# The low part of a weight chunk in two VectorE products of 512 words in place of one of 1024

**Trace summary.** The page is one execution under the profiler, slowest core; times in us unless marked ns, Lnnn a source line. Parts: engine busy times, 40 slices in busy tenths (PEclk is TensorE's granted clock), DMA queues, the critical chain, the costliest instruction groups (busy, mean ns, idle before and its releaser), DMA issues.

```text
span 1448.3 us, 25388 instructions
## 1 busy us (share of the span) xinstructions
PE 1362.2 (94%) x8774; PEld 835.6 (58%) x8774; DVE 1164.5 (80%) x1633; ACT 1004.6 (69%) x2000; POOL 921.4 (64%) x762
## 2 busy tenths in 40 slices
PE   4957999999899999999998689999999999999999
PEld 3545747887388865888476534444444444436887
DVE  7888928997199955999289579999999999994565
ACT  6337727886288845888275559999999999984333
POOL 4136667888787888888886077777776777662000
PEclk9859999999999999999999899999999999999999
DMA  9438486459636866584613489898888898894321
GB/s 341 152 118 304 125 284 203 115 186 357 217 91 216 283 225 198 177 288 113 194 26 98 149 286 301 296 297 299 301 298 293 298 300 296 294 289 154 138 88 59
DMA packets 91607, 316.60 MB, mean 219 GB/s; under 512 B 23754, under 2 KB 25988, under 8 KB 80859
## 3 DMA queue, kind: packets, MB, share of 16 engines
q1 hardware_dynamic: 45832, 202.57, 37.4%
q0 software_dynamic: 45648, 112.41, 28.2%
HBM read 378.96 MB, written 77.16 MB: 315 GB/s over the span
## 4 chain that ended last, share of the span: by engine, by line
PE 64%; POOL 13%; DVE 9%; DMA 7%; issue 5%; ACT 1%; SPq 0%; DVEq 0%; POOLq 0%; ACTq 0%
PE pair L1609 22%; PE pair L1750 10%; POOL sorted_edges L1921 9%; PE pair L1769 6%; PE pair L1766 5%; PE pair L1646 3%; PE pair L1860 3%; PE pair L1871 3%; PE pair L1715 3%; DMA arena<-node_table,arena 3%; DVE arena L1052 2%; PE pair L1663 2%; PE pair L1600 1%; POOL pair_rows L1911 1%; PE pair L1814 1%
## 5 line engine op out<-in xcount | busy, mean ns | idle before, releaser
L1921 POOL DMA_INDIRECT sorted_edges<-arena x320 | 472.8, 1477 | 107.7 <-issue 99.9
L909 DVE TENSOR_TENSOR weights_hl<-arena,weights_hl 128x1024 fp32r<-128x1024 f32 x342 | 405.4, 1223 | 62.1 <-ACT weights_hl L1240 58.9
L1954 POOL DMA_INDIRECT arena<-node_table,arena x352 | 336.8, 957 | 165.2 <-issue 78.9
L1240 ACT ACTIVATE weights_hl<-arena 128x1024 fp32r<-128x1024 f32 x342 | 351.8, 1059 | 46.5 <-PE pair L1609 46.3
L1609 PE MATMUL pair<-weights_hl,rows_hl 128*128 128x512 f32 x1368 | 326.1, 395 | 4.2 <-ACT weights_hl L1240 3.0
L1052 DVE TENSOR_TENSOR arena<-pair,arena 128x768 f32<-128x768 f32 x352 | 318.6, 946 | 0.0
L1609 PEld LDWEIGHTS pair<-weights_hl,rows_hl 128*128 128x128 f32 x1368 | 251.8, 189 | 69.8 <-DVE weights_hl L909 10.4
L1750 PE MATMUL pair<-arena 64*128 64x512 f32 x704 | 193.8, 638 | 10.9 <-DVE arena L1052 7.6
L1609 PE MATMUL pair<-weights_hl,hidden_hl 128*128 128x512 f32 x684 | 165.7, 395 | 0.0
L1401 ACT ACTIVATE arena<-arena 128x32 f32<-128x32 bf16 x704 | 157.8, 314 | 1.7 <-DVE arena L1020 1.7
L1609 PEld LDWEIGHTS pair<-weights_hl,hidden_hl 128*128 128x128 f32 x684 | 124.9, 188 | 25.6
(11 more groups left out here) (287 smaller groups left out, 1535.9 us busy)
## 6 DMA issues: line engine op xcount, KB each, us to landing
arena<-in_w SPq DMA_DIRECT2D x73, 2048.0 KB, 9.0
arena<-in_w SPq DMA_DIRECT2D x85, 1024.0 KB, 9.3
sums<-arena SPq DMA_DIRECT2D x88, 512.0 KB, 6.5
other_down<-in_w SPq DMA_DIRECT2D x8, 1024.0 KB, 11.7
arena<-in_v SPq DMA_DIRECT2D x16, 512.0 KB, 4.4
pair_rows<-arena SPq DMA_DIRECT2D x1, 5934.0 KB, 26.4
arena<-pair_rows SPq DMA_DIRECT2D x23, 256.0 KB, 3.5
arena<-node_table,arena POOLq DMA_INDIRECT x352, 4.4
```

The lines of the kernel that those rows point to most:

```text
L909: v.tensor_tensor(out=part[s][:, 1], in0=by_chunk(n)[4], in1=part[s][:, 0].bitcast(F32), op=ALU.subtract).then_inc(v_low, 1)
L1240: a.activation(out=part[s][:, 0], in_=cols, func=ACT.Copy).then_inc(a_high, 1)
L1921: g.indirect_dma_start(out=sorted_edges, out_offset=bass.IndirectOffsetOnAxis(ap=slot_i[:, j:j + 1], axis=0), in_=er[:, j, :], in_offset=N ...
L1954: g.indirect_dma_start(out=row, out_offset=None, in_=table, in_offset=bass.IndirectOffsetOnAxis(ap=senders[:, i:i + 1], axis=0)).then_inc( ...
```

**Old kernel.**

| what | value |
|---|---|
| median of 3 runs | 1454.73 us (1453.85 to 1455.74) |
| profiled execution | 1450.26 us, span 1448.3 us |
| granted TensorE clock, mean over the span | 0.976 |
| PE busy | 1362.2 us, 94% of the span |
| DVE busy | 1164.5 us, 80% |
| ACT busy | 1004.6 us, 69% |
| POOL busy | 921.4 us, 64% |
| L909, the low part: VectorE busy | 405.4 us, 342 instructions |
| chain that ended last | PE 64%, POOL 13%, DVE 9%, DMA 7%, issue 5% |
| of it, the matmuls of split chunks (L1609) | 22% |
| of it, the scatters of edge records (L1921) | 9% |

**Reference program.**

```python
def _L0_ffn_ref(x, gate_w, w1, w3, w2):
    ...
    gate_logits = xf @ gate_w.T
    weights, indices = jax.lax.top_k(gate_logits, TOP_K)
    weights = jax.nn.softmax(weights, axis=-1)
    combine = jnp.zeros((N, E), dtype=xf.dtype).at[jnp.arange(N)[:, None], indices].add(weights)
    out = jnp.zeros_like(xf)
    for e in range(E):
        h = jax.nn.silu(xf @ w1[e].T) * (xf @ w3[e].T)
        y = h @ w2[e].T
        out = out + combine[:, e:e + 1] * y
    return out.reshape(B, T, D)
...
    x = x + _L0_gnn_ref(_layernorm(x, axis=-1), edge_index_t)
    x = x + _L0_ffn_ref(_layernorm(x, axis=-1)[None], ...)[0]
    x = x + _L1_gnn_ref(_layernorm(x, axis=-1), edge_attr_4, edge_attr_8, edge_index, ...)
    x = x + _L1_ffn_ref(_layernorm(x, axis=-1)[None], ...)[0]
```

**Modification.** The instruction that makes the low part of a chunk, 128x1024 words, becomes two, one for the columns 0 to 511 and one for the columns 512 to 1023. Both stand behind the same waits, and the semaphore `v_low` is raised once, by the second. Nothing else is changed.

```diff
                 v.wait_ge(a_high, n + 1)
                 if n >= NW3:
                     v.wait_ge(*used((n - NW3) // NCH, (n - NW3) % NCH))
-                v.tensor_tensor(out=part[s][:, 1], in0=by_chunk(n)[4], in1=part[s][:, 0].bitcast(F32),
-                                op=ALU.subtract).then_inc(v_low, 1)
+                for cols in (slice(0, 512), slice(512, 1024)):
+                    low = v.tensor_tensor(out=part[s][:, 1, cols], in0=by_chunk(n)[4][:, cols],
+                                          in1=part[s][:, 0, cols].bitcast(F32), op=ALU.subtract)
+                low.then_inc(v_low, 1)
```

**Effect.** Run time stayed within half a per cent, up by 0.34%.

The kernel takes 1460.38 us after the change (1456.94 to 1462.51, 11 runs) and 1454.73 us before (1451.8 to 1461.4, 11 runs). The ratio is 1.0034, with a 95% interval of 1.0019 to 1.0050: slower, by 2.8 to 7.3 us. The profiled execution after took 1460.38 us with a span of 1458.4 us; the one before is one of the quickest of its kernel, so the two traces stand 10.1 us apart, while the medians stand 5.65 us apart.

What follows compares the result with a forecast made beforehand. The prediction took TensorE's matmuls to bound the expert tiles, VectorE close behind. Late low parts cost about 0.3 us a tile over some 13 tiles, about 4 us on 1454.7, giving 1458.5 us, range 1453.5 to 1468.

Steps and rivals of the forecast that it cites:

- slower as the likelier side: Whole kernel: chance 0.54 for slower, 0.42 for within 0.2%, 0.04 for faster by over 0.2%.
- The size of one instruction: VectorE's low products: two of 512 words cost 1.20 us against 1.13, so 0.07 us a chunk, 23 us in all.
- The delay of a tile: Weight load behind a block's two products: 0.13 us late, up to three times a tile, 0.2 to 0.4 us a tile.
- The part that is swallowed at the end: End of experts: GpSimd's add at 790.06 follows the 782.51 scaling, swallowing about 7 us; some 13 tiles count.
- The prediction's sum of 4 us: Expert stage: 13 tiles times 0.3 us of delay reach the end, about 4 us added to the kernel.
- The other side: Expert stage: matmuls have work queued, VectorE's 1.3 us idle a tile absorbs all, kernel stays at 1454.7 us; within 0.2%: 0.42.

Runs made afterwards that it cites:

- the two traces of before: Two profiled executions of the kernel before, no edit: the first of 1450.26 us, the second from a follow-up run that took 1454.3 us.
- the larger set of runs of before: The kernel before, no edit, timed again in the same job as the follow-up kernels: 1453.0 us.

**Why the prediction held, and where its steps missed.**

The prediction gave 1458.5 us, a range of 1453.5 to 1468 us, and slower as the likelier side; measured were 1460.38 us and a ratio of 1.0034. The range and the direction held, and so did the kind of cause: an added instruction's fixed part in front of a low part that TensorE waits for. Two of its terms were too small, and that the time came out within 2 us of its sum is in part luck: less of the loss reached these medians than the traces show.

**The cause.** The kernel became slower because the low parts for which TensorE waits come later, by the added instructions that stand in front of them: 0.52 us in each of 19 tiles. TensorE multiplies with a chunk in three passes; the second reads the low part, and the third stands behind it. Three buffers turn, so ScalarE can make the high part of a chunk only when TensorE is done with the one three before; VectorE then makes the low part, and TensorE waits for it. At some chunks of a tile VectorE stands idle for ScalarE and so starts each time from TensorE's own progress; what VectorE does from there to the next low part that TensorE waits for is on this loop. With two products for just the nine chunks on it (2, 5, 6, 9, 10, 13, 14, 15 and 16 of 0 to 17) the kernel took 1460.64 us, 1.0047 times the kernel before, and a tile 27.05 us, against 27.09 with all 18 halved and 26.57 before. With two products for the nine others it took 1453.25 us, 0.9994 times, and a tile 26.57 us. The same 171 added instructions make nearly all of a tile's loss or none of it. And with all 18 halved but the first half signalled by itself, so that TensorE starts on it early, a tile took 26.45 us: VectorE had the same instructions, and only the lateness was gone.

**The size of one instruction.** The prediction put an added instruction at 0.07 us, from products whose starts stood 0.60 us (512 words) and 1.13 us (1024 words) apart. Right: VectorE's busy time rose by 21.6 us for 342 of them, 0.063 us each. That no signal stands between the halves of a chunk saves nothing: four halves in a row take 2.49 us after the change and 2.48 us with a signal behind each, so that their starts are 0.60 us apart either way ((2.49 - 0.68) / 3). The Trainium skill, page "VectorE: DVE Perf Modes", section "The TRN2 errata — SBUF-src ops pay a fixed extra latency per instruction", gives (N+151)/0.96 ns for an fp32 `tensor_tensor` add of N words, measured as 691 ns at 512. By that formula 1024 words would be 1224 ns, an estimate; these subtractions took 685 and 1223 ns, so the trace agrees within 1%. The same page of the Trainium skill, section "The DRAIN you can't avoid", measured eight `tensor_copy` with a semaphore behind each and with one behind the last alone, and found the same time; the trace agrees with 2.48 and 2.49 us. It also says that an instruction waits for the pipeline to empty, and that one that is not held starts earlier; the trace agrees with the second, as starts stand 0.60 us apart at a length of 0.68 us. By lengths alone, two times 685 less 1223 ns, two halves would have cost 0.15 us more than one product, over twice what they did.

**The delay of a tile: mis-sized.** The prediction saw the right kind of place, the first low part behind VectorE's other products of a block, and added 0.13 us at up to three places a tile, 0.2 to 0.4 us. Measured were 0.52 us (27.09 minus 26.57). The trace after shows four waits of the weight loads in a tile, 0.21 to 0.36 us each: at chunks 2, 6, 10 and 16 of 0 to 17, where the trace before shows two, of 0.24 and 0.22 us, at chunks 2 and 10. None gives its delay back to the next: counted from the first matmuls of chunk 14, 0.31 us are lost by the wait of chunk 2, and 0.53 us by that of chunk 10. The prediction had VectorE run without a gap behind the two products of a block. The trace of before has a gap there, three low parts later, in front of chunk 13:

```profile
265.05 1.23 DVE L909 TENSOR_TENSOR weights_hl<-arena,weights_hl 128x1024 fp32r<-128x1024 f32 x1 [0.17 <-ACT weights_hl L1240]
```

From that gap four low parts, 13 to 16, lead to the wait of chunk 16, which the prediction didn't have. It counted at most three places with two added instructions each; there are four, with nine in front of them, and nine times 0.063 us is 0.57 us, an estimate that is near the 0.48 to 0.52 us measured.

**The part that is swallowed at the end: wrong.** The prediction took the 7.5 us from the last scaling to GpSimd's last add as room for delay, and so counted 13 of the 19 tiles. But the next layer's first statistics, on VectorE, also stand behind VectorE's edge tables, which it starts only when its low parts and TensorE are done, 1.24 us after the last scaling starts both before and after the change. Where GpSimd had no backlog the statistics began 15.55 to 15.57 us after the last scaling; in the two traces of before, with the backlog, 16.78 and 16.98 us. So the room was 1.2 to 1.4 us and not 7, and all 19 tiles count: 19 times 0.52 is 9.9 us of lost TensorE time. The backlog isn't even swallowed by the delay: with the nine chunks halved that cost TensorE nothing it was gone as well.

**What came out.** 9.9 us, less the 1.2 to 1.4 us of backlog that is no longer there, makes about 8.6 us, an estimate. The two traces of before put the start of the statistics 10.1 and 7.6 us earlier than after the change, and their executions are 10.1 and 6.1 us shorter. The medians of the first comparison are 5.65 us apart, its interval ends at 7.3 us, and the larger set of runs of before (median 1453.0 us) would put the difference at 7.4 us. The closest pair without a backlog on either side, nine chunks halved on the loop and nine off it, has its statistics 8.1 us and its medians 7.4 us apart (1460.64 and 1453.25 us). The prediction's sum of 4 us is under half of the 8.6 us, by both of the errors above. Left open is why the first comparison shows less than 8.6 us: executions of the kernel before spread from 1449.24 to 1463.53 us, and the runs don't tell how much of the tiles' loss is given back in which execution.

**The other side.** The strongest way to no change was that the idle time of VectorE absorbs all. It does so for nine of the 18 chunks, whose halves filled the idle time behind them; for the nine on the loop there was none between them and the low part that TensorE waits for.

**What to carry to other kernels.**

In a ring of buffers over three engines, an engine's idle time takes up added work only where it lies between that work and the next result that is waited for; look from each wait forward to the next awaited result, and count the instructions between. Splitting an instruction without using its earlier first result only adds its fixed cost, here 0.063 us each. With the first half signalled by itself a tile took 26.45 us in place of 27.09, but the kernel took 1465.11 us against 1453.0 before, since GpSimd then came last. Before delay at a stage's end is taken as swallowed by one late engine, follow every engine that the next stage waits for.

**What the runs showed of the hardware.**

- GpSimd's scatters were not equally long in all kernels, though their work is the same: 1477 and 1472 ns on average in the two traces of before, 1381 ns with all chunks halved, 1421 and 1422 ns with nine halved, 1481 ns with all halved and the first half signalled by itself. Single ones last 1.18 us, or 1.50 us and up. The cause was not tried.
- VectorE's `tensor_tensor` of 1800 words took 1.97 us alone and 5.67 us where it started beside GpSimd's copies. Timeline of the kernel after:

```profile
795.03 1.97 DVE L604 TENSOR_TENSOR arena<-arena 128x1800 f32<-128x1800 f32 x1
...
797.89 3.52 POOL L1943 COPY arena<-arena 128x704 f32<-128x704 f32 x4
...
799.10 5.67 DVE L604 TENSOR_TENSOR arena<-arena 128x1800 f32<-128x1800 f32 x1
...
801.53 1.34 POOL L1948 CAST arena<-arena 128x352 bf16<-128x352 f32 x1
```

In the first trace of before the copies came later, from 791.08 us, and a product of 88 words beside them took 4.22 us where it takes 0.25 us alone. Both end about their own time behind the end of GpSimd's last cast: 1.90 us behind it here (804.77 and 802.87), 0.13 us in the trace of before (796.17 and 796.04), as if they had stood still until GpSimd was done; no run tried that by itself. A reduction at 797.03 us, which also ran beside the copies, kept its 2.03 us. Either way some 4 us are lost to the copies, in both kernels, which is one reason why the time from the last scaling to the statistics hardly moves.
